# Layer 0: the second norm by rows, the gate product split around the graph's sum, sorting weighed in quarters, 56 expert blocks

## The edit

The mixer's last norm was ScalarE normalising, TensorE turning, ScalarE scaling, TensorE turning back and VectorE adding; now VectorE adds the shift to x and then each tile by two instructions, with scale and shift as rows. The gate product moves out of the routing phase: x without the graph's term is turned and multiplied by Wg within the slots, the tanh term is multiplied in the loop that turns it back, and mean and deviation are applied to the 25 x 8 scores at the end. The routing phase keeps the normalising, now on ScalarE with six buffers, and its stores; the second matrices of the experts are loaded by ScalarE's queue at its start. Weighing in the edge sort goes in four parts over four slots, and the starts and paces of the stages are new. The expert blocks are counted for 2 x 3125 rows and not for 2 x 3200.

```diff
-FBLK0 = blocks_for(2 * T * P, X)
+FBLK0 = blocks_for(2 * N, X)
+KV, QUERY, MLP = (91, 4.2), (215, 4.4), (340, 4.0)
+GATE = 2
+RANK0 = [None, 0, -12, -16]
+PERM = (25, -18)
+PARTS = 4
+WEIGH, PLACE = 3, 5
...
-        first = GBLK0[g - 1] + (0 if g == 1 else -12)
+        first = GBLK0[g - 1] + RANK0[g]
...
-        start, stop = first + 19, GBLK0[g] - 22
+        start, stop = first + PERM[0], GBLK0[g] + PERM[1]
...
-            put("perm_weigh", b, slot + 3)
-            put("perm_place", 2 * b, slot + 6)
-            put("perm_place", 2 * b + 1, slot + 7)
-        put("unpack", g, GBLK0[g] - 13)
+            for k in range(PARTS):
+                put("perm_weigh", (b, k), slot + WEIGH + k)
+                put("perm_place", (b, k), slot + PLACE + k)
+        put("unpack", g, GBLK0[g] + PERM[1] + 9)
...
-        s = 100 + 4 * t
+        s = pace(KV, t)
...
-        s = 222 + 4 * t
+        s = pace(QUERY, t)
...
-        s = 332 + 4 * t
+        s = pace(MLP, t)
...
-        s = 443 + (3 * t) // 2
-        put("last_norm", t, s)
-        put("last_flip", t, s + 2)
-        put("last_turn", t, s + 4)
-        put("last_out", t, s + 6)
-        put("last_add", t, s + 7)
+    for k in range(5):
+        put("shift", k, pace(MLP, T - 1) - 20 + 4 * k)
+    for i in range(0, T, 2):
+        put("last", i, min(pace(MLP, T - 1) + 15 + i // 2, EBLK))
+    for t in range(T):
+        slot = pace(MLP, T - 1) + 17 + t * GATE // 2
+        put("gate_flip", t, slot)
+        put("gate_turn", t, slot + 2)
+        put("gate_sum", t, slot + 4)
...
+                    elif stage == "shift":
+                        q = slice(5 * i, 5 * i + 5)
+                        dve.tensor_tensor(m.x[:, q, :], m.x[:, q, :], lnrow[:, 1, :].unsqueeze(1).to_broadcast([P, 5, C]), ALU.add)
+                    elif stage == "last":
...
+                        for t in both:
+                            past(dve, s_x2, t - 1)
+                            dve.scalar_tensor_tensor(out=ta[t % 2][:, :], in0=mix[:, t, :], scalar=m.mean[:, t:t + 1], in1=lnrow[:, 0, :],
+                                                     op0=ALU.subtract, op1=ALU.mult).then_inc(s_scaled, 1)
+                        for t in both:
+                            dve.wait_ge(s_scaled, t + 1)
+                            dve.scalar_tensor_tensor(out=m.x[:, t, :], in0=ta[t % 2][:, :], scalar=m.rstd[:, t:t + 1], in1=m.x[:, t, :],
+                                                     op0=ALU.mult, op1=ALU.add).then_inc(s_x2, 1)
...
+                        flips(m.x[:, i, :], first[s], s_gfl)
+                    elif stage == "gate_sum":
+                        pe.wait_ge(s_gturn, i + 1)
+                        for h in range(CH):
+                            ins = pe.matmul(gate[:, i * X:(i + 1) * X], tc[s][:, h, :], wg[:, h, :], start=False, stop=False)
...
                     ins = pe.transpose(m.psum[4 + t % 4][:, h * P:h * P + P], turned[:, h, t * P:(t + 1) * P], m.ident[:, :])
                 ins.then_inc(s_turned, 1)
+                for h in range(CH):
+                    ins = pe.matmul(gate[:, t * X:(t + 1) * X], turned[:, h, t * P:(t + 1) * P], wg[:, h, :], start=False,
+                                    stop=t == T - 1 and h == CH - 1)
+            ins.then_inc(s_scored, 1)
...
+            dve.wait_ge(s_end, T)
+            moments()
+            dve.wait_ge(s_scored, 1)
...
+            moments_end(3)
+            dve.wait_ge(s_mom, 4)
...
+            link(dve.tensor_tensor(shift[:, :, :], wide(nmr[:, :]), each(wsum[:, :]), ALU.mult))
+            dve.tensor_tensor(m.score[:, :, :], gate[:, 0:T * X].rearrange("p (t e) -> p t e", t=T), wide(m.rstd[:, :]), ALU.mult)
+            link(dve.tensor_tensor(shift[:, :, :], shift[:, :, :], each(bg[:, :]), ALU.add))
+            link(dve.tensor_tensor(m.score[:, :, :], m.score[:, :, :], shift[:, :, :], ALU.add))
...
         def _(act):
-            stats_scalar(act, m, s_var, s_std)
+            def norm(t):
+                past(act, s_kept[t % NORMED], 16 * (t // NORMED))
+                act.activation(xs[t % NORMED][:, :], m.x[:, t, :], ACT.Identity, bias=m.nmr[:, t:t + 1],
+                               scale=m.rstd[:, t:t + 1]).then_inc(s_row, 1)
+
+            for e in range(X):
+                act.dma_start(w2[:, e, :, :], d.f0_w2[e, :, :].rearrange("(h p) o -> p h o", p=P)).then_inc(m.s_w2, 16)
+            for t in range(2):
+                norm(t)
             act.wait_ge(s_diff, 1)
             act.activation(m.prob[:, :, 1], top[:, :, 1], ACT.Exp).then_inc(s_exp, 1)
+            for t in range(2, T):
+                norm(t)
```

More of the change, by code:

```diff
@@ L325, in plan @@
         put("mlp_keep", t, s + 12)
-        s = 443 + (3 * t) // 2
-        put("last_norm", t, s)
-        put("last_flip", t, s + 2)
-        put("last_turn", t, s + 4)
-        put("last_out", t, s + 6)
-        put("last_add", t, s + 7)
-    put("blocks_of_kv", 0, 208)
-    for k, slot in ((1, 328), (2, 441)):
+    for k in range(5):
[7 more added lines that the diff above has]
+        put("gate_sum", t, slot + 4)
+    put("blocks_of_kv", 0, pace(KV, T - 1) + 12)
+    for k, slot in ((1, pace(QUERY, T - 1) + 10), (2, pace(MLP, T - 1) + 13)):
         put("moments", k, slot)
@@ L352, in phase_graph0 @@
     s_raw, s_fl, s_turn, s_hid, s_gelu, s_y, s_st2, s_mix2 = m.sems("g0", "raw fl turn hid gelu y st2 mix2")
-    s_raw2, s_fl2, s_turn2, s_y2, s_x2, s_fold, s_folded = m.sems("g0", "raw2 fl2 turn2 y2 x2 fold folded")
+    s_scaled, s_x2, s_fold, s_folded = m.sems("g0", "scaled x2 fold folded")
+    s_wg, s_gfl, s_gturn, s_gsum, s_scored, s_end = m.sems("g0", "wg gfl gturn gsum scored end")
     s_flat, s_evac, s_achain, s_bvar, s_bstd, s_aff, s_tanh, s_turned, s_whole = m.sems("g0", "flat evac achain bvar bstd aff tanh turned whole")
@@ L398, in phase_graph0 @@
         b1 = sb("mb1", [P, CH])
-        lncol = sb("lncol", [P, 5, CH])
+        lncol = sb("lncol", [P, 3, CH])
+        lnrow = sb("lnrow", [P, 2, C])
         bncol = sb("bncol", [P, 2, CH])
         bd = sb("bd", [P, CH, KVW])
-        nmr = sb("nmr", [P, T])
+        nmr = m.nmr
+        wg = sb("wg", [P, CH, X])
+        bg = sb("bg", [P, X])
+        wsum = sb("wsum", [P, X])
+        shift = sb("shift", [P, T, X])
         z = sb("z", [P, CH, 4])
@@ L415, in phase_graph0 @@
         kv = m.psum[6]
+        gate = m.psum[3]
+        free = m.psum[0:3] + m.psum[4:8]
         early_bank, late_bank = m.psum[0], m.psum[7]
@@ L454, in _ @@
             sp.dma_start(b1[:, :], d.mb1).then_inc(s_w, 16)
-            for i, v in enumerate((d.ln1_g, d.ln1_b, d.mb2, d.ln2_g, d.ln2_b)):
+            for i, v in enumerate((d.ln1_g, d.ln1_b, d.mb2)):
                 sp.dma_start(lncol[:, i, :], v).then_inc(s_w, 16)
+            for i, v in enumerate((d.ln2_g, d.ln2_b)):
+                sp.dma_start(lnrow[:, i, :], v.rearrange("(a c) -> a c", a=1).to_broadcast([P, C])).then_inc(s_w, 16)
             for i, v in enumerate((d.bn_w, d.bn_b)):
                 sp.dma_start(bncol[:, i, :], v).then_inc(s_w, 16)
+            sp.dma_start(wg[:, :, :], d.f0_wg.rearrange("(h p) e -> p h e", p=P)).then_inc(s_wg, 16)
+            sp.dma_start(bg[:, :], d.f0_bg.rearrange("(a c) -> a c", a=1).to_broadcast([P, X])).then_inc(s_wg, 16)
             for t in range(T):
@@ L547, in _, with perm_weigh @@
             chain = Chain(act, s_achain)
-            def perm_weigh(i):
+            def perm_weigh(i, k):
                 act.wait_ge(s_blocks, i + 1)
                 p = pay_of(i)
-                for u in range(PB):
+                part = range(k * PB // PARTS, (k + 1) * PB // PARTS)
+                for u in part:
                     act.activation(p[:, u, 0, :], p[:, u, 1, :], ACT.Identity, scale=packed[:, i * PB + u:i * PB + u + 1])
-                for u in range(PB):
+                for u in part:
                     ins = act.activation(p[:, u, 1, :], p[:, u, 1, :], ACT.Identity, scale=wcol[:, i * PB + u:i * PB + u + 1])
@@ L600, in _ @@
                         ins.then_inc(s_gelu, 1)
+                    elif stage == "gate_turn":
+                        act.wait_ge(s_gfl, i + 1)
+                        past(act, s_gsum, i - 1)
+                        act.activation(flat2(tc[s]), first[s][:, 0:C], ACT.Copy).then_inc(s_gturn, 1)
                     elif stage == "mlp_keep":
@@ L603, in _ @@
                         act.activation(mix[:, i, :], second[0][:, 0:C], ACT.Copy).then_inc(s_mix2, 1)
[L604 to L616, removed]
             act.wait_ge(s_x2, T)
@@ L621, in _ @@
                 act.wait_ge(s_flat, i + 1)
-                act.activation(turned[:, h, k * 512:k * 512 + n], m.psum[i % 8][:, 0:n], ACT.Copy).then_inc(s_evac, 1)
+                act.activation(turned[:, h, k * 512:k * 512 + n], free[i % 7][:, 0:n], ACT.Copy).then_inc(s_evac, 1)
             for h in range(CH):
@@ L631, in _ @@
                                    scale=aff[:, 0, h:h + 1]).then_inc(s_tanh, 1)
```

(127 more changed lines are left out.)

35 lines of the change are left out of this document (18 added, 17 removed).

## The program it belongs to

```python
# mixer, end
x1 = layer_norm(t + x, ln1_g, ln1_b)
h = gelu(x1 @ W1.T + b1)
y = h @ W2.T + b2
mix = layer_norm(y + x1, ln2_g, ln2_b)
# graph
output = segment_sum(support[edge_col] * edge_w, edge_row, N)
gnn = tanh((output - mean) * rsqrt(var + eps) * bn_weight + bn_bias)
x = x + gnn + mix
# experts
gate = layernorm(x) @ Wg.T + bg
top, idx = top_k(gate, 2); p = softmax(top)
x = x + sum_e combine[e] * (relu(layernorm(x) @ W1[e].T + b1[e]) @ W2[e].T + b2[e])
```

## The kernel as it stood

| what | value |
|---|---|
| median of three runs | 1822.16 us (1817.81 to 1822.17) |
| the profiled execution's own time | 1824.47 us |
| its span | 1822.6 us |
| PE / PEld / DVE / ACT / POOL busy | 85% / 72% / 57% / 45% / 41% |
| mean granted clock | 0.914 |
| blocks' gathers, first and last start | 85.2 and 786.4 us |
| PE busy, granted clock, 785 to 832 us | 28.60 of 47 us, 0.67 |
| PE busy, granted clock, 832 to 885 us | 33.52 of 53 us, 0.50 |
| PE busy, granted clock, 915 to 1320 us | 405.00 of 405 us, 1.00 |

### One profiled run, no edit

One profiled execution on the slowest core, in us unless ns is written; L12 is line 12 of the kernel. 1 busy time (PEld: TensorE's weight loads), 2 busy tenths in 40 slices (PEclk: granted clock), 3 DMA queues, 4 the chain that ended last, 5 costly groups with the idle time before them and its releaser, 6 DMA issues. The chain is left out here.

```text
span 1822.6 us, 29436 instructions
## 1 busy us (share of the span) xinstructions
PE 1545.3 (85%) x8775; PEld 1310.4 (72%) x8776; DVE 1036.0 (57%) x2319; ACT 827.6 (45%) x2498; POOL 740.1 (41%) x857
## 2 busy tenths in 40 slices
PE   4879689976898898767399999999939979994997
PEld 3747557755776687446399999999926669994886
DVE  6888776668888555656722232233258676624332
ACT  3339467763777676850032332232214436671110
POOL 1377756664666677720123333333200073001443
PEclk9959889996999999975599999999969989996999
DMA  4133623252335733332611111111056334233552
GB/s 150 48 95 108 98 68 87 85 77 71 93 93 177 190 107 105 104 35 67 223 32 32 36 36 32 36 34 36 25 173 188 106 90 124 104 117 119 173 182 90
DMA packets 98806, 175.28 MB, mean 96 GB/s; under 512 B 26417, under 2 KB 67946, under 8 KB 98444
## 3 DMA queue, kind: packets, MB, share of 16 engines
q0 software_dynamic: 37040, 105.62, 22.4%
q1 hardware_dynamic: 60422, 67.12, 11.3%
q10 hardware_dynamic: 1238, 1.23, 0.2%
HBM read 137.82 MB, written 38.01 MB: 96 GB/s over the span
## 5 line engine op out<-in xcount | busy, mean ns | idle before, releaser
L503 POOL DMA_INDIRECT g_rows<-support,g_idx x488 | 467.9, 959 | 241.4 <-issue 124.8
L975 PE MATMUL banks<-g_rows,g_hot 128*128 128x256 f32 x976 | 295.7, 420 | 92.4 <-DVE g_acc L731 49.4
L975 PEld LDWEIGHTS banks<-g_rows,g_hot 128*128 128x128 f32 x976 | 182.1, 206 | 161.8 <-issue 112.0
L731 DVE TENSOR_TENSOR g_acc<-g_acc,banks 128x256 f32 x488 | 204.6, 419 | 138.1 <-PE banks L975 86.6
L1294 ACT ACTIVATE ex_hs<-banks,ex_b 128x128 f32<-128x128 f32 x456 | 124.2, 384 | 319.3 <-PE banks L1218 319.3
L1218 PEld LDWEIGHTS banks<-ex_xt,ex_w 128*128 128x128 f32 x1824 | 214.5, 193 | 4.7 <-DVE ex_xt L1307 0.9
L1218 PE MATMUL banks<-ex_xt,ex_w 128*128 128x128 f32 x1824 | 215.0, 277 | 1.2 <-DVE ex_xt L1307 1.2
L1358 PE MATMUL banks<-ffn_w,ex_hs 128*128 x912 | 206.1, 379 | 0.0
L545 ACT ACTIVATE g_hot<-g_hot,g_recw 128x128 f32<-128x128 f32 x488 | 158.7, 391 | 86.0 <-DVE g_hot L725 85.9
L1358 PEld LDWEIGHTS banks<-ffn_w,ex_hs 128*128 128x128 f32 x912 | 168.9, 190 | 20.7
L931 PE MATMUL banks<-ffn_w 128*128 128x272 f32 (+1 forms) x640 | 160.7, 395 | 18.7 <-ACT ffn_w L555 18.5
(11 more groups left out here) (397 smaller groups left out, 2578.1 us busy)
## 6 DMA issues: line engine op xcount, KB each, us to landing
ffn_w<-in_f_w SPq DMA_DIRECT2D x16, 1024.0 KB, 11.8
hidden<-ar_ht SPq DMA_DIRECT2D x25, 512.0 KB, 3.0
f_wd<-in_f_wd SPq DMA_DIRECT2D x8, 1024.0 KB, 7.8
g_rows<-support,g_idx POOLq DMA_INDIRECT x488, 2.8
cp_y<-results SPq DMA_DIRECT2D x10, 512.0 KB, 7.6
graph<-cp_gr SPq DMA_DIRECT2D x25, 130.0 KB, 3.3
support<-g_td SPq DMA_DIRECT2D x25, 128.0 KB, 1.7
normed<-rt_xs SPq DMA_DIRECT2D x25, 128.0 KB, 1.7
```

What stands on the lines that cost most here:

```text
L503: pool.indirect_dma_start(out=rows[j % RING][:, :], out_offset=None, in_=d.support, in_offset=bass.IndirectOffsetOnAxis(ap=idx[:, j:j + 1] ...
L731: dve.tensor_tensor(a, a, out_bank[j % 6].unsqueeze(1), ALU.add).then_inc(s_add, 1)
L975: pe.matmul(out_bank[j % 6], hot[j // EB % 3][:, j % EB, :], rows[j % RING][:, :], start=True, stop=True).then_inc(s_sum, 1)
```

## On the chip

The edit saved 0.83% of the run time.

| | median us | runs |
|---|---|---|
| kernel before | 1822.0 | 4, 1817.81 to 1822.17 |
| changed kernel | 1806.56 | 4, 1806.19 to 1807.69 |

The ratio is 0.9917 with a 95% interval of 0.9902 to 0.9933: the change saves 15.4 us, where 44 were forecast and 24 was the least of the range.

A forecast was written before the change was run, and what follows sets the result against it. Three successive stretches were taken to bound the kernel: 488 edge blocks, the routing, and expert blocks with TensorE always busy. Routing 21, experts 7 and edge blocks 16 summed to 44 us less, 1778 us, range 1756 to 1798.

The forecast's parts named there:

- Edge blocks: The 488 edge blocks: some of the gathers' 117 us of waits should go, 16 us less, the least certain term.
- Scores: Routing, last statistic to first use of the scores: of 40 us an estimated 6 us remain, so 34 us go.
- The loop that turns the tanh term back: Routing, 14.8 us for 25 tiles: four gate product loads a tile could make TensorE its limit, 6 us more.
- the upper bound that the forecast had worked out: Loop turning the tanh term back, if TensorE becomes its limit: at most 25 x 1.2 us.
- Behind the scores: Routing's end: ScalarE's weight loads, normalisings and last stores take about 38 us beside VectorE's 30 us, 7 us more.
- Experts: Expert blocks, where a block takes 7.2 us: one fewer saves 7 us.
- The way to slower that the forecast named: Edge blocks: new slots collide, VectorE's waits for later placing stall gathers, cost 50 us, giving 1844 us; chance of slower 0.02.

## Review

### Why the forecast missed

The forecast was 44 us less, 1778 us; 15.4 us less were measured. Its five terms, with what the profiled executions show:

- Edge blocks: some of the gathers' 117 us of waits were to go, because weighing in quarters holds ScalarE for less time in a row and the mixer's last norm leaves ScalarE and TensorE; 16 us less expected, 2.9 us measured. This is the step that failed, and the main cause of the outcome: the forecast took off the old norm's work from the last slots and never put the gate product in its place. Within each of these slots TensorE's product was followed by a ScalarE copy and only then by TensorE's next turning, so an edge block took 2.79 us, where the gathers come 1.25 us apart. With the copy and the product moved to one slot behind each other, all else the same, it took 2.02 us, the sum was done 16.7 us sooner and the kernel took 1788.3 us. With the gate product left out of the slots the sum was done another 4.7 us sooner; that is about what its own work costs at a clock that had fallen to 0.50. Without it the new slots gained more than expected, 24.3 us, but moving the norm, one of the two reasons given, did not earn it: a lead of 23 gathers (449 for 426) was there at 710 us, before either kernel had normalised a tile for the second norm, and none was added behind it. Moving the norm made VectorE busy for 32.9 of the 35 us from 710 to 745 us, extra work that the forecast named without a price. How the gain divides between weighing in quarters and the new starts and paces of the stages no run shows.
- Scores: normalising, turning and scoring tile by tile between the last statistic and the first use of the scores were to go but for 6 us, 34 us less; 35.4 us were measured, from 39.8 to 4.4 us. This step was right.
- The loop that turns the tanh term back, 6 us more expected, 12.7 measured. The mechanism was right: the gate product's four weight loads a tile make TensorE the limit. The size was that of the upper bound that the forecast had worked out, 25 x 1.2 us for the loop; it then took 6 us, about half of what the bound adds, and gave no reason. The clock was 0.50 for all of the loop, as before the change. With the product left out of the loop it took 17.3 us again instead of 30.0.
- Behind the scores, eight weight loads and 25 normalisings on ScalarE were to outlast VectorE's sort of 30 us by 7 us; 10.1 measured to the first expert block. ScalarE's queue did hold both the issuing of the loads (18.0 us) and the normalisings, as said. The forecast left out the last bias load behind them, which landed 6.4 us after its issue and ended the phase. But freeing ScalarE brings little: with the loads issued by GpSimd the stretch fell only from 45.6 to 42.7 us, since 8 MB of weights now move while the rows are being stored, and the stores' median landing rose from 1.7 us before the change to 6.5 us. Before, the stores were done when the loads began. The Trainium skill says in "DMA: Bandwidth & Descriptors", section "Issuing engines are not separate DMA queues", that transfers started by different engines share the same 16 DMA engines and interleave; that run agrees, as SyncE's stores landed in a median of 6.5 us beside GpSimd's loads, and in 2.1 us in the changed kernel, where the loads were issued first.
- Experts, one block of 57 left out, 7 us less expected, none measured. The block left out did shorten the stage by 6.5 us, but GpSimd's drain behind its last store took 9.2 us instead of 0.55, and layer 1 began 6.5 us later behind the last turning. With 57 blocks the drain was 0.55 us and the kernel took 1805.4 us, not measurably other than with 56.

The sum: -2.9 - 0.9 + 12.7 - 35.4 + 10.1 - 6.5 + 6.5 - 1.4 = -17.8 us between the two profiled executions. The way to slower that the forecast named, late placing that stalls the gathers at a group's start, did not come: GpSimd waited once for a group's sorted indices, 7.2 us, as before.

What stays open: why the clock fell between 710 and 740 us, and why a drain depends on the number of blocks. The clock's fall is not the gate product's doing, as with the product left out of the slots it was 0.50 at 740 us too. TensorE's share of busy time there does not set the two kernels apart either: it was busy 26.5 of the 35 us from 710 to 745 us at a mean granted clock of 0.71 after the change, and 27.5 of 35 us at 1.00 before it.

### What to carry to other kernels

- When stages are hung on a common list of slots, look for a pair of engines that wait for each other twice within one slot. With two buffers, a distance of two slots between stages put such a round trip into each slot here, and a distance of one took it out; the work was the same, and 18 us of 1806 hung on it.
- An engine that is given the work of two others can hold up a third behind it. Look at the busy share of the receiving engine in that stretch, and at how far each stage is, not at the first one alone: here the gathers were 21 blocks ahead and TensorE 13.
- Price what a change puts into a stretch as carefully as what it takes out, and at the clock that the rows of that stretch show. Gains that were real here (24 us of lead, 35 us of scores) were largely spent by their replacements.
- A load that is issued earlier starts to compete earlier: count what has to land beside it before the phase can end.

### What the runs showed of the hardware that was not expected

- TensorE busy without a gap did not get its full clock back in some stretches. In the tanh loop, with weight loads back to back and products 8 columns wide between transposes, it was busy 29.5 of 30 us and the granted clock stayed 0.50 (1.2 GHz); before the change, without these products, it was busy 14.8 of 17.3 us there, at 0.50 as well. In the first expert block it was busy 6.5 of 7 us at a mean of 0.56, and from 896 us on it had 1.00 (2.4 GHz). In the last edge blocks, with the gate's copy and product moved one slot apart, it was busy 31.7 of 33 us at 0.54. The Trainium skill says in "TensorE: Matmul & The Clock Gate", section "What's actually happening", that the clock follows how busy the array has been of late; the share of busy time in these records is not enough to tell when it will rise.

Busy time by engine of three stretches of the changed kernel (tanh loop, first expert block, the expert blocks after it):

```profile
808.30:838.30 30.00, 29.47 (x150) 29.41 (x150) 18.95 (x50) 7.90 (x10) 0.00 (x0) 0.50 0.00 1
889.00:896.00 7.00, 6.50 (x34) 6.50 (x34) 1.78 (x3) 0.00 (x0) 2.00 (x3) 0.56 0.15 40
896.00:1284.00 388.00, 387.29 (x2680) 365.20 (x2678) 117.19 (x213) 117.55 (x432) 126.68 (x212) 1.00 0.11 34
```

- GpSimd's drain behind the same kind of store took 9.2 us in all six kernels with 56 expert blocks and 0.55 us in both with 57, the one before the change and the changed one with its 57th block put back. In the changed kernel it went with a 6.5 us later start of layer 1.
- Eight loads of 1 MB took ScalarE's queue 18.0 us to issue and GpSimd 7.1 us.
